# A pre-norm attention and feed-forward layer on one core: the next batch's first two score tiles between the halves of the first layer, row regroups moved last, and the setup's order changed

## The diff under test

Per batch: `scores(b+1, 0)` goes ahead of the second turn of the feed-forward rows, and `scores(b+1, 1)` comes right behind that turn, ahead of pairs 4 to 7, which get banks 4 to 7. The row maxima and exponentials follow that order. The regroups of the rows come behind all four regroups of probabilities. GpSimd takes the reciprocal roots of the second norm two tiles at a time, adds b2 in pieces between the output sums, and splits both halves of the keys after four tiles of roots. Queries 2 and 3 use banks 0 and 1, ScalarE splits the queries and both key halves earlier. In the setup the first layer's signs are turned between scores 0, 1 and 2, the second layer's between scores 4 and 5, and the key splits come ahead of the later query splits.

```diff
-        PAIR_BANK = (2, 0, 2, 4, 2, 4, 2, 4)
+        PAIR_BANK = (2, 0, 2, 4, 4, 6, 4, 6)
+        def q_bank(b, k):
+            return QO_BANK + k % 2 if b == 0 or k < 2 else k - 2
...
# SyncE
                     for q in range(TH):
                         regroup_probs(b + 1, q)
-                        if q > 0 and q <= N2 and b + 2 < B:
-                            regroup_rows(b + 2, q - 1)
+                    if b + 2 < B:
+                        for n in range(N2):
+                            regroup_rows(b + 2, n)
...
# GpSimd
+            def root_ffn(b, m):
+                pair = slice(2 * m, 2 * m + 2)
+                pool.wait_ge(aggr2, T * b + 2 * m + 2)
+                pool.tensor_tensor(ve2[:, pair], mv2[:, pair, 1], eps[:, pair], ALU.add).then_inc(vareps2, 1)
+                pool.wait_ge(vareps2, T // 2 * b + m + 1)
+                pool.tensor_tensor(rstd2[:, pair], ve2[:, pair], mhalf[:, pair], ALU.pow).then_inc(rstd2_set, 1)
+                pool.wait_ge(rstd2_set, T // 2 * b + m + 1)
+                for q in range(2 * m, 2 * m + 2):
+                    pool.tensor_scalar(nmr2[:, q:q + 1], ...).then_inc(nmr2_set, 1)
...
                 lo_probs(b, 6)
-                rstd_ffn(b, 0)
-                rstd_ffn(b, 1)
+                lo_probs(b, 7)
+                root_ffn(b, 0)
+                root_ffn(b, 1)
                 if more:
                     split_keys(b + 1, 0)
-                rstd_ffn(b, 2)
-                rstd_ffn(b, 3)
-                lo_probs(b, 7)
-                if more:
                     split_keys(b + 1, 1)
                 if b + 2 < B:
-                    rstd_attention(b + 2)
-                for q in tiles_of(1):
-                    rstd_ffn(b, q)
+                    root_attention(b + 2)
+                root_ffn(b, 2)
+                root_ffn(b, 3)
                 if more:
                     lo_values(b + 1)
-                add_b2(b)
+                add_b2(b, range(0, 3))
                 for r in range(T):
                     add_ffn(b, r)
-                    if more and r in (1, 3, 4):
-                        lo_probs(b + 1, (1, 3, 4).index(r))
+                    if r + 3 < T:
+                        add_b2(b, range(r + 3, r + 4))
+                    if more and r in (2, 3, 5):
+                        lo_probs(b + 1, (2, 3, 5).index(r))
...
# ScalarE
                 exponentials(b, 7)
+                hi_outputs(b, 0)
                 if more:
                     hi_queries(b + 1, range(0, 1))
                 hi_probs(b, 6)
                 if more:
-                    hi_queries(b + 1, range(1, 2))
-                hi_outputs(b, 0)
-                if more:
-                    hi_queries(b + 1, range(2, QG))
+                    hi_queries(b + 1, range(1, QG))
                 hi_probs(b, 7)
                 if more:
                     hi_keys(b + 1, 0)
-                normalize_ffn(b, range(0, 2))
-                if more:
                     hi_keys(b + 1, 1)
-                normalize_ffn(b, range(2, 4))
+                normalize_ffn(b, range(0, 4))
...
                 normalize_ffn(b, range(6, 8))
-                gelu_pairs(b, range(2, 3))
+                gelu_pairs(b, range(2, 4))
+                if more:
+                    hi_values(b + 1, range(2, QG))
                 hi_rows_ffn(b, 1)
-                gelu_pairs(b, range(3, 4))
-                if more:
-                    hi_values(b + 1, range(2, QG))
                 gelu_pairs(b, range(4, J))
...
                 exponentials(b + 1, 0)
+                exponentials(b + 1, 1)
                 if b + 2 < B:
                     normalize_attention(b + 2, tiles_of(0))
-                exponentials(b + 1, 1)
+                exponentials(b + 1, 2)
                 if b + 2 < B:
                     normalize_attention(b + 2, tiles_of(1))
                 hi_probs(b + 1, 0)
-                exponentials(b + 1, 2)
                 hi_probs(b + 1, 1)
                 exponentials(b + 1, 3)
...
# VectorE
-                if more:
-                    lo_queries(b + 1, range(0, 2))
                 lo_outputs(b, 0)
                 if more:
-                    lo_queries(b + 1, range(2, 3))
+                    lo_queries(b + 1, range(0, 3))
...
                 split_pair(b, 0)
                 split_pair(b, 1)
+                split_pair(b, 2)
                 lo_rows_ffn(b, 1)
-                split_pair(b, 2)
                 split_pair(b, 3)
                 if more:
                     row_max(b + 1, 0)
+                    row_max(b + 1, 1)
                 for k in range(4, J):
                     split_pair(b, k)
...
-                row_max(b + 1, 1)
                 scale_outputs(b, 0, more)
                 scale_outputs(b, 1, more)
-                turn_probs(b + 1, 0)
                 row_max(b + 1, 2)
                 scale_outputs(b, 2, more)
+                turn_probs(b + 1, 0)
+                row_max(b + 1, 3)
                 turn_probs(b + 1, 1)
                 scale_outputs(b, 3, more)
-                row_max(b + 1, 3)
                 turn_probs(b + 1, 2)
...
# TensorE
# in queries
-                    if k >= 2:
-                        pe.wait_ge(ql_set, QG * b + k - 1)
-                    bank = ps[:, QO_BANK + k % 2, :]
+                    if k >= 2 and b == 0:
+                        pe.wait_ge(ql_set, k - 1)
+                    if k == 2 and b > 0:
+                        pe.wait_ge(exp_set, T * b - 1)
+                    bank = ps[:, q_bank(b, k), :]
...
# in scores
                 if q == 1 and b > 0:
-                    pe.wait_ge(gelu_set, J * (b - 1) + 7)
+                    pe.wait_ge(gelu_set, J * (b - 1) + 3)
...
# in turn_rows_ffn
-                if n == 0:
+                if n == 0 and more:
+                    pe.wait_ge(ql_set, QG * (b + 2))
+                elif n == 0:
...
# in hidden_pair
                 if k == 4:
                     pe.wait_ge(x2l_set, N2 * (b + 1))
-                if k >= 4:
+                    pe.wait_ge(gelu_set, J * b + 4)
+                if k >= 6:
                     pe.wait_ge(gelu_set, J * b + k - 1)
...
# in ffn_row
-                if r == 0 and more:
-                    pe.wait_ge(gelu_set, J * (b + 1))
+                if r == 0:
+                    pe.wait_ge(gelu_set, J * (b + 1) - (1 if more else 0))
...
# the order of a batch
                 hidden_pair(b, 3)
-                turn_rows_ffn(b, 1)
                 if more:
                     scores(b + 1, 0)
+                turn_rows_ffn(b, 1, more)
+                if more:
+                    scores(b + 1, 1)
                 for k in range(4, J):
                     hidden_pair(b, k)
...
-                scores(b + 1, 1)
                 ffn_row(b, 0, more)
                 ffn_row(b, 1, more)
                 scores(b + 1, 2)
                 ffn_row(b, 2, more)
-                ffn_row(b, 3, more)
                 scores(b + 1, 3)
-                for r in range(TH, T):
+                for r in range(3, T):
                     ffn_row(b, r, more)
```

More of the change, by code:

```diff
@@ L402, in add_bias, with add_b2 @@
                     pool.tensor_tensor(xin[s][:, t, :], xin[s][:, t, :], bias_bc[:], ALU.add).then_inc(xbias_added, 1)
-            def add_b2(b):
+            def add_b2(b, tiles):
                 s = b % X_SLOTS
-                pool.wait_ge(xn2_set, T * (b + 1))
-                for t in range(T):
+                for t in tiles:
+                    pool.wait_ge(xn2_set, T * b + t + 1)
                     pool.tensor_tensor(xin[s][:, t, :], xin[s][:, t, :], b2_bc[:], ALU.add).then_inc(b2_added, 1)
@@ L556, in _ @@
             act.wait_ge(ccol_set, 1)
-            hi_queries(0, range(0, 2))
+            hi_queries(0, range(0, 1))
             hi_keys(0, 0)
+            hi_queries(0, range(1, 2))
+            hi_keys(0, 1)
             hi_queries(0, range(2, QG))
-            hi_keys(0, 1)
             act.wait_ge(wo_turned, 1)
@@ L567, in _, with signs1, mean_sizes1 @@
                                accum_out=alpha2[:, c:c + 1]).then_inc(alphas_set, 1)
+            def signs1(pieces):
+                for k in pieces:
+                    c, n = divmod(k, 2)
+                    act.wait_ge(signs_turned, k + 1)
+                    act.activation(sgn1[:, c, half(n)], ps[:, QO_BANK + k % 2, :], ACT.Copy).then_inc(sgn1_set, 1)
+            def mean_sizes1(js):
+                act.wait_ge(signs_set, 1)
+                for j in js:
+                    act.activation(w1s[:, j, :], w1s[:, j, :], ACT.Abs, scale=1.0 / D,
+                                   accum_out=alpha1[:, j:j + 1]).then_inc(alphas_set, 1)
             exponentials(0, 0)
@@ L570, in _ @@
             act.activation(Nh[:].rearrange("p c d -> p (c d)"), ps[:, 7, :], ACT.Copy).then_inc(nh_set, 1)
+            signs1(range(0, 2))
             exponentials(0, 1)
+            signs1(range(2, 2 * C))
+            mean_sizes1(range(0, 2))
```

(87 more changed lines are left out.)

42 lines of the change are left out of this document (16 added, 26 removed).

## What the kernel has to compute

```python
x = x + attention(layernorm(x))      # Q, K, V, O with biases; scores times a Gaussian mask over the keys
x = x + ffn(layernorm(x))

def attention(x):
    Q, K, V = x @ Wq.T + bq, x @ Wk.T + bk, x @ Wv.T + bv
    scores = (Q @ K.T / sqrt(256)) * mask
    return softmax(scores) @ V @ Wo.T + bo

def ffn(x):                          # w1: 1024 x 256, w2: 256 x 1024, each binarized:
    h = gelu(x @ bw1.T + b1)         # bw = mean(|w|, axis=1) * sign(w)
    return h @ bw2.T + b2
```

## The kernel as it stood

| | |
|---|---|
| median of 3 runs | 1689.43 us (1686.38 to 1689.51) |
| the profiled execution | 1686.97 us, span 1685.2 us |
| TensorE busy | 1494.7 us, 89% |
| VectorE busy | 1114.0 us, 66% |
| GpSimd busy | 1110.6 us, 66% |
| ScalarE busy | 881.3 us, 52% |
| mean granted TensorE clock | 0.955 of full |
| chain that ended last, by engine | PE 37%, DVE 24%, ACT 12%, POOL 11%, SP's queue 6%, DMA 6%, issue 4% |

### Profiler output for the unedited kernel

One profiled execution on the slowest core, in us unless ns is written; L12 is line 12 of the kernel. 1 busy time (PEld: TensorE's weight loads), 2 busy tenths in 40 slices (PEclk: granted clock), 3 DMA queues, 4 the chain that ended last, 5 costly groups with the idle time before them and its releaser, 6 DMA issues.

```text
span 1685.2 us, 21104 instructions
## 1 busy us (share of the span) xinstructions
PE 1494.7 (89%) x7709; PEld 1262.6 (75%) x7709; DVE 1114.0 (66%) x1576; ACT 881.3 (52%) x1238; POOL 1110.6 (66%) x1161
## 2 busy tenths in 40 slices
PE   6788998889988898998889988899888979988997
PEld 4677777777777776877777777778777768777876
DVE  6766675666767567676676756667675676755745
ACT  3665563645646455464555636456464554635433
POOL 3666766766758576676667667667675766756744
PEclk8999999999999999999989999999999999999999
DMA  5524516254251544506344152442515435052230
GB/s 174 108 63 76 125 24 100 77 81 120 47 118 37 91 110 67 128 13 100 94 75 125 24 98 79 76 125 44 115 43 92 110 64 129 15 97 72 51 75 26
DMA packets 107939, 138.50 MB, mean 82 GB/s; under 512 B 11822, under 2 KB 95164, under 8 KB 107836
## 3 DMA queue, kind: packets, MB, share of 16 engines
q1 hardware_dynamic: 107808, 137.15, 39.0%
q10 hardware_dynamic: 28, 0.01, 0.0%
HBM read 37.49 MB, written 16.78 MB: 32 GB/s over the span
## 4 chain that ended last, share of the span: by engine, by line
PE 37%; DVE 24%; ACT 12%; POOL 11%; SPq 6%; DMA 6%; issue 4%; DVEq 0%; POOLq 0%; ACTq 0%
PE ps L969 14%; PE ps L944 10%; DVE probs L751 9%; DVE probs L749 6%; DMA probs<-g 5%; SPq L296 4%; POOL rstd L391 3%; PE ps L992 3%; PE ps L1043 3%; POOL kl L376 3%; PE ps L1044 3%; POOL nmr L394 3%; DVE nmax L707 2%; DVE probs L720 2%; SPq L306 2%
## 5 line engine op out<-in xcount | busy, mean ns | idle before, releaser
L384 POOL TENSOR_TENSOR probs<-probs 128x512 fp32r<-128x512 f32 x256 | 325.9, 1294 | 166.4 <-ACT probs L503 164.8
L1043 PE MATMUL ps<-sgn,probs 128*128 128x256 f32 x1024 | 279.0, 307 | 83.2 <-DVE ys L759 79.4
L1043 PEld LDWEIGHTS ps<-sgn,probs 128*128 128x128 f32 x1024 | 217.0, 212 | 97.2 <-DVE ys L759 89.3
L969 PE MATMUL ps<-probs,xnh 128*128 128x512 f32 x1024 | 284.9, 392 | 4.0 <-ACT probs L503 4.0
L1044 PE MATMUL ps<-sgn,probs 128*128 128x256 f32 x1024 | 272.9, 301 | 0.0
L715 DVE STREAM_TRANSPOSE probs<-probs 128x1024 f32<-128x1024 f32 x128 | 158.9, 1242 | 170.6 <-DMA probs<-g 170.4
L503 ACT ACTIVATE probs<-probs 128x1024 fp32r<-128x1024 f32 x128 | 135.4, 1058 | 255.5 <-DVE probs L715 255.5
L497 ACT ACTIVATE g<-ps,nmax 128x1024 f32<-128x1024 f32 x128 | 142.4, 1113 | 193.5 <-DVE nmax L707 193.4
L538 ACT ACTIVATE g<-ps,cols,alpha 128x512 f32<-128x512 f32 x256 | 184.8, 773 | 77.7 <-PE ps L1030 59.0
L969 PEld LDWEIGHTS ps<-probs,xnh 128*128 128x128 f32 x1024 | 190.5, 189 | 42.9 <-issue 4.8
L1044 PEld LDWEIGHTS ps<-sgn,probs 128*128 128x128 f32 x1024 | 216.8, 212 | 0.9
(11 more groups left out here) (114 smaller groups left out, 2767.0 us busy)
## 6 DMA issues: line engine op xcount, KB each, us to landing
probs<-g SPq DMA_DIRECT2D x512, 128.0 KB, 3.4
xrow<-in_L_attn_x_dram SPq DMA_DIRECT2D x32, 512.0 KB, 8.4
xin<-in_L_attn_x_dram SPq DMA_DIRECT2D x32, 512.0 KB, 8.5
out_dram<-xin SPq DMA_DIRECT2D x31, 512.0 KB, 4.7
regrouped_rows<-xn SPq DMA_DIRECT2D x120, 128.0 KB, 4.9
w1s<-in_L_ffn_w_dram SPq DMA_DIRECT2D x1, 1024.0 KB, 10.6
w2s<-in_L_ffn_w_dram SPq DMA_DIRECT2D x1, 1024.0 KB, 12.2
mask_bc<-mask_dram SPq DMA_DIRECT2D x1, 512.0 KB, 8.2
```

What stands on the lines that cost most here:

```text
L384: pool.tensor_tensor(ptl(q)[:, half(n)], pt(q)[:, half(n)], pth(q)[:, half(n)].bitcast(F32), ALU.subtract).then_inc(ptl_set, 1)
L969: last = pe.matmul(ps[:, PV_BANK + c, :], xv[:, j, tile(c)], probs[:, lo, first:first + TH, tile(j)], start=k == 0, stop=k == len(parts) - 1)
L1043: pe.matmul(bank, probs[:, 0, r, tile(j)], sgn2[:, j, :], start=j == 0, stop=False)
```

## On the chip

Faster: a run takes 5.2% less time than it did.

The changed kernel took 1600.47 us (median; 1596.21 to 1606.14) beside 1688.83 us for the kernel before: 0.9481 of it, 95% interval 0.945 to 0.9513, or 88 us less. The forecast was 1625 us with a range of 1588 to 1672.

A forecast was written before the change was run, and what follows sets the result against it. TensorE was taken to bound the kernel, busy nearly all the time. Net 4.5 + 2.0 - 2.2 = 4.3 us per batch, 15 times, is 65 us; 1689.4 - 65 is about 1625 us, range 1588 to 1672.

The forecast's parts named there:

- The stage and the wait: Second-layer rows on TensorE waiting for a scaled output, 79.4 us in 31 waits, behind the third tile's transfer.
- The transfer term: Row regroups off the queue's path (2.4 us): third tile lands 4 us earlier, about 4.5 of 7.2 us per batch return.
- 4.5 of the 7.2 us: Second-layer stage of TensorE: 4.65 us idle plus 2.6 us of slow clock lost; about 4.5 us expected back.
- The second turn's cover: First scores placed to cover TensorE's wait at the second turn of the feed-forward rows, 2.0 us per batch.
- The charge of 2.2 us: Deducted per batch for a wait at the third row and a longer first-turn wait, four-tile roots preceding the key split.
- a wait at the third row: VectorE's unshortened order of splits, maxima and scales was to turn some of the gain into waiting there.
- as long as before: VectorE's order of splits, maxima and scales was taken as unchanged in length, limiting the gain.
- The setup: The change's setup part was expected to give perhaps nothing sure.
- The forecast for the slower side: Late row regroups stall VectorE at each batch's head, first turn waits longer: 1.5 us per batch net, 1712 us; slower 0.07.

## Review

### Why the prediction was right, and where its sizes were off

**The main cause.** The kernel went from 1688.8 to 1600.5 us mainly because the row regroups moved behind the four regroups of probabilities. With that one move alone the kernel before took 1620.6 us (67 us less), and with that one move undone the changed kernel took 1680.1 us (79.7 us more). All the rest of the change is worth 7 us without it (against 1687.3 us for the kernel before, timed beside that run) and 20 us with it. The parts do not add up: one of the rest, the additions of b2 in pieces, took 41 us off the kernel before by itself. If they are worth as much in the changed order, the other parts together would cost some 34 us while the rows stand between the probabilities; no run shows that apart. The row move and the additions in pieces, both on the kernel before and nothing else, were not run.

**The stage and the wait were right.** The prediction named the second-layer rows' wait for a scaled output as the place where the time lay, behind the third tile's transfer. That wait fell from 79.4 to 9.7 us, and the same matmuls took 22.7 us less busy time. The third tile was forecast 4 us earlier; in the batches shown its turn on VectorE began 3.7 us earlier (16.8 instead of 20.5 us after the first matmul of the second layer).

**The transfer term was undersized.** The prediction let 4.5 of the 7.2 us come back that TensorE lost per batch in this stage, in waiting and in slow clock. With the row regroups alone put back between those of the probabilities the changed kernel loses 79.7 us, 5.7 us for each of the 14 batches that have them: 55.7 us of waits for scaled outputs and 23.7 us of busy time. The stage of the batch shown is 5.7 us shorter too (22.3 instead of 28.0 us): 3.7 us of wait, and 2.0 us in its last two rows, which now run at full clock. So the wait was about as forecast, and more of the slow clock went than the forecast let go. The prediction also priced the row regroups by their issues, four of 0.6 us or 2.4 us in the queue. Most of what stood in the way was bytes: four transfers of 128 KB are 0.524 MB, 3.5 us at the 148 GB/s at which the transfer engines ran full. With equally many issues of nearly no bytes in the old place the kernel took 1618.6 us: 1.3 us per batch go with the issues and 4.4 us with the bytes, slow clock included. The Trainium skill ("DMA: Bandwidth & Descriptors", "Issuing engines are not separate DMA queues") says that all issuers' transfers end on the same 16 engines and that the issue time is usually small beside the transfer itself. The runs agree that the bytes weigh more, but here the 2.4 us of issuing are not small beside the 3.5 us of transfer.

**The second turn's cover was right in size, partly by luck.** The prediction gave 2.0 us per batch, the mean wait of a turn, for putting score tile 0 ahead of the second turn. With the tile behind the turn the kernel took 1629.1 us, 28.6 us or 1.9 us per batch more. But that sum has parts that the prediction did not name: 40.6 us more wait at the turns and 15.1 us more busy time, less 22.8 us of wait ahead of pair 4 (the fifth of the eight first-layer pairs).

**The charge of 2.2 us was right in sum by luck.** The prediction charged it for a longer wait at the first turn and a wait at the third row. The first turn's wait did grow, from 1.7 us to between 2.8 and 3.1 us, and behind 11 of 15 such waits the clock fell to the lower level: in the batch shown eight transposes took 1.97 instead of 1.09 us. With the old order of roots and key splits the changed kernel took 1581.6 us, so this part cost 18.9 us or 1.3 us per batch. No wait came up at the third row; the 0.65 us that are left stand ahead of the seventh row, where 4.36 us had stood. Not named was the new wait of 1.65 us ahead of pair 4, where ScalarE's copy of the turned rows had come behind another gelu and two value copies; with the copy put first that wait went from 26.5 to 5.1 us in all and the time fell by 11.9 us, 0.8 us per batch. That is less than the wait; the waits on exponentials grew by 3.5 us. In sum 1.3 + 0.8 is 2.1 us per batch, beside the 2.2 us that were charged.

**What the sum leaves open.** The forecast was 65 us and 88 us were measured. The row move accounts for 12 us of the difference (79.7 us where 4.5 us in 15 batches are 67.5). The cover and the two costs came out as priced, to within 3 us. The other 10 us or so are put down to no part by any run; the parts overlap, as the additions of b2 show, so their values need not add up.

**VectorE's order was not "as long as before".** The prediction took its splits as unchanged. Those that had run beside GpSimd's additions sped up from 1.64 to 1.23 us; over the whole run a split took 1.28 instead of 1.49 us. Putting the additions in pieces is worth 41 us on the kernel before (1646.4 us with that alone). In the changed kernel, additions in one block again cost nothing (1601.8 us), but there they slowed the splits and copies by 21 us in all and not by the 62 us of before. A likely reading is that once the rows are out of the way, the end of the splits no longer sets when the third tile lands. Whether the early second maximum is needed for that was not isolated: with score tile 1 and its maximum put back behind the last split, the second layer's rows did not wait at all, and the time lost (1650.8 us) came from elsewhere, above all from pair 4, which waited 75.5 us in all instead of 26.5.

**The setup** was taken as nothing sure, and is nothing: with the old setup the changed kernel took 1597.7 us, beside 1600.5.

**The forecast for the slower side**, that row regroups landing late would stall the head of each batch, did not come true, though a row transfer of 5.69 us does stand on the chain there now.

### What to carry to other kernels

Price a transfer that stands ahead of an awaited one by its bytes at the rate of the full transfer engines, not by its issues, and let anything that is needed later follow. Where a wait is followed by a stretch at the lower clock, covering part of it can pay twice: here 1.8 us of matmuls (an estimate from their durations) moved ahead of a wait of 2.8 to 3.1 us gave 42 us, where the two waits concerned account for 18 us and shorter busy time for 22 us. A change that pays in sum can carry parts that cost: three changes of order (ScalarE's copy of the turned rows earlier, the first turn later, GpSimd's first key split ahead of half of the roots) gave another 72 us (1528.4 us).

### What the runs showed of the hardware

- SBUF to SBUF regroups in pieces of 128 KB filled the transfer engines at about 148 GB/s in this kernel, and a 128 KB transfer took between 3.6 us (median of the probabilities, rows last) and 6.2 us (median of the rows, between the tiles) to land.
- Within 8 us of the start of a turn, TensorE's clock fell to the lower level (0.50 granted in the two slices of 2 us shown) behind all nine waits of 3.08 to 3.14 us and behind two of six of 2.78 to 2.91 us at the first turn of the changed kernel, behind 13 of 15 waits of 2.05 to 2.40 us with the old order of roots, behind 8 of 16 waits of 2.1 to 2.2 us at the second turn of the kernel before, and behind none of 15 waits of 1.7 us or of 15 waits of 1.0 to 1.3 us. With only ScalarE's copy of the turned rows moved ahead, two waits of 3.11 us had no such fall behind them. A wait's length alone thus does not decide it. In two batches the fall came at different points: after 3.10 us the transposes behind the wait were slow already (1.97 us), after 2.79 us they ran at full pace (1.09 us) and the matmuls behind them were slow.
- A VectorE split of 128x1024 float32 took 1.23 us just behind GpSimd's additions and 1.64 us beside them, and an addition of 128x256 took 0.74 us by itself and 1.36 us beside the splits.
